# GpSimd's residual of six batches placed behind the scan steps, and bias rows made in the stage of the norms

## What was changed

GpSimd waits until all batches are normalised, does the residual of batches 0 and 1 at full width, and that of batches 2 to 7 in 24 pieces of 128x256, each released by a step of the scan's `h_in`. The eight operations of the bias rows move to VectorE's steps of batches 2 to 6 in the stage of the norms.

```diff
@@ -328,6 +329,8 @@
         SWEEP_STEPS = SWEEPS * SEG_LEN
+        RES_FULL = 2
+        RES_ALL = RES_FULL + 2 * (B - RES_FULL)
         N_IN_SCAN = SWEEP_STEPS - 1
@@ -459,11 +462,34 @@
             for b in range(B - 3, B):
                 second(b, b % 2)
             pool.wait_ge(rstd2_done, B)
-            for b in range(0, B):
-                pool.wait_ge(z2_done, b + 1)
-                g.tensor_tensor(h_all[:, b, :, :], h_all[:, b, :, :], row(R_GA, b), ALU.mult).then_inc(res_chain, 1)
-                pool.wait_ge(res_chain, b + 1)
-                g.tensor_tensor(h_all[:, b, :, :], h_all[:, b, :, :], x_all[:, b, :, :], ALU.add).then_inc(res_done, 1)
+            parts = [0]
+
+            def residual(b, first, cols):
+
+                part = (slice(None), b, slice(first // P, (first + cols) // P), slice(None))
+                parts[0] += 1
+                g.tensor_tensor(h_all[part], h_all[part], row(R_GA, b)[:, 0:cols // P, :], ALU.mult).then_inc(res_chain, 1)
+
+            def residual_add(b, first, cols):
+
+                part = (slice(None), b, slice(first // P, (first + cols) // P), slice(None))
+                pool.wait_ge(res_chain, parts[0])
+                g.tensor_tensor(h_all[part], h_all[part], x_all[part], ALU.add).then_inc(res_done, 1)
+
+            pool.wait_ge(z2_done, B)
+            for b in range(RES_FULL):
+                residual(b, 0, 512)
+                residual_add(b, 0, 512)
+            step = 0
+            for b in range(RES_FULL, B):
+                for half in range(2):
+                    step += 1
+                    pool.wait_ge(step_in, min(step, SWEEP_STEPS))
+                    residual(b, 256 * half, 256)
+                for half in range(2):
+                    step += 1
+                    pool.wait_ge(step_in, min(step, SWEEP_STEPS))
+                    residual_add(b, 256 * half, 256)
 
 
             def prepare_x1(n):
@@ -500,7 +526,7 @@
-            pool.wait_ge(res_done, B)
+            pool.wait_ge(res_done, RES_ALL)
@@ -758,6 +784,29 @@
...
+            def bias_rows(b):
+
+                if b == 2:
+                    dve.wait_ge(in_late, 64)
+                    chain(v.tensor_copy(bg_part[:, 0, :], bg3[:, :]))
+                    v.tensor_tensor(bg_rest[:, 0, :], bg3[:, :], bg_part[:, 0, :], ALU.subtract).then_inc(bg_chain, 1)
+                elif b == 3:
+                    dve.wait_ge(bg_chain, 1)
+                    chain(v.tensor_copy(bg_part[:, 1, :], bg_rest[:, 0, :]))
+                    v.tensor_tensor(bg_rest[:, 1, :], bg_rest[:, 0, :], bg_part[:, 1, :], ALU.subtract).then_inc(bg_chain, 1)
+                elif b == 4:
+                    dve.wait_ge(bg_chain, 2)
+                    v.tensor_scalar_mul(bg_mix[:, :], bg_part[:, 0, :], ident[0:3, 0:1]).then_inc(bg_chain, 1)
+                    v.tensor_copy(bg_part[:, 2, :], bg_rest[:, 1, :]).then_inc(bg_chain, 1)
+                elif b == 5:
+                    dve.wait_ge(bg_chain, 4)
+                    v.scalar_tensor_tensor(out=bg_mix[:, :], in0=bg_part[:, 1, :], scalar=ident[0:3, 1:2], in1=bg_mix[:, :],
+                                           op0=ALU.mult, op1=ALU.add).then_inc(bg_chain, 1)
+                elif b == 6:
+                    dve.wait_ge(bg_chain, 5)
+                    v.scalar_tensor_tensor(out=bg_rows[:, :], in0=bg_part[:, 2, :], scalar=ident[0:3, 2:3], in1=bg_mix[:, :],
+                                           op0=ALU.mult, op1=ALU.add).then_inc(bg_done, 1)
+
             def spread_h(b, par):
                 dve.wait_ge(in_x, 16 * 3)
                 dve.wait_ge(h_done, b + 1)
@@ -768,6 +817,7 @@
                 if has_ahead:
                     spread(lambda j: x_all[:, b + 2, j, :], stats1[:, par], spread1)
                 shift(b, par, has_ahead)
+                bias_rows(b)
                 spread_h(b, par)
 
             dve.wait_ge(in_x, 16 * 3)
@@ -800,17 +850,6 @@
                                        rs[:, 1, 1, j:j + 1], mr[:, 1, 1, j:j + 1], ALU.mult, ALU.add)
             done.then_inc(z2_done, 1)
 
-            dve.wait_ge(in_late, 64)
-            chain(v.tensor_copy(bg_part[:, 0, :], bg3[:, :]))
-            chain(v.tensor_tensor(bg_rest[:, 0, :], bg3[:, :], bg_part[:, 0, :], ALU.subtract))
-            chain(v.tensor_copy(bg_part[:, 1, :], bg_rest[:, 0, :]))
-            chain(v.tensor_tensor(bg_rest[:, 1, :], bg_rest[:, 0, :], bg_part[:, 1, :], ALU.subtract))
-            chain(v.tensor_copy(bg_part[:, 2, :], bg_rest[:, 1, :]))
-            chain(v.tensor_scalar_mul(bg_mix[:, :], bg_part[:, 0, :], ident[0:3, 0:1]))
-            chain(v.scalar_tensor_tensor(out=bg_mix[:, :], in0=bg_part[:, 1, :], scalar=ident[0:3, 1:2], in1=bg_mix[:, :],
-                                         op0=ALU.mult, op1=ALU.add))
-            v.scalar_tensor_tensor(out=bg_rows[:, :], in0=bg_part[:, 2, :], scalar=ident[0:3, 2:3], in1=bg_mix[:, :],
-                                   op0=ALU.mult, op1=ALU.add).then_inc(bg_done, 1)
             for g in range(GROUPS):
                 dve.wait_ge(delta_out, g + 1)
                 v.tensor_scalar(drive[:, g * T:(g + 1) * T], bank[:, PROJ_B[g], :], small_rep[:, S + P:S + P + 1],
@@ -1039,7 +1078,7 @@
-            dve.wait_ge(res_done, B)
+            dve.wait_ge(res_done, RES_ALL)
```

More of the change, by code:

```diff
@@ L215, in adaln_block @@
         bg_done = sem("bg_done")
+        bg_chain = sem("bg_chain")
         small_done = sem("small_done")
```

## What the kernel has to compute

```python
# x: 8 batches of 512 tokens of 128 features; sa, ca, ga, sb, cb, gb: rows made from cond
h = _layernorm(x) * (1 + ca) + sa
x = x + ga * attn(h)          # attn(h) = (scan states @ C) * gate + h
h = _layernorm(x) * (1 + cb) + sb
x = x + gb * ffn(h)           # 32 routed experts and 8 zero experts, top 6
...
# inside attn, xn = _layernorm(h) * ln_gamma + ln_beta
delta = sigmoid(xn @ w_delta + b_delta)
B_t = xn @ w_in + b_in
gate = sigmoid(xn @ w_gate + b_gate)
h_new = tanh(h * d_t @ A + b_t)      # one per token, in order
```

## Where the time went without the edit

| what | value |
|---|---|
| time, median of 3 runs (lowest, highest) | 429.1 us (429.06, 429.23) |
| the profiled execution: own time, span | 429.11 us, 427.4 us |
| busy in the span: PE, DVE, ACT, POOL | 386.6, 298.6, 247.2, 244.2 us |
| mean granted TensorE clock, share of full speed | 0.958 |
| granted clock, 42 to 59 us and 59 to 66 us | 0.85, 0.64 |
| granted clock, 66 to 97 us | 1.00 |
| busy from 42 to 59 us: PE, DVE, ACT, POOL | 6.60, 16.34, 3.13, 16.45 us |
| busy from 66 to 79 us: PE, DVE, ACT, POOL | 13.00, 9.28, 7.73, 0.00 us |

### Profiler output for the unedited kernel

One profiled execution on the slowest core, in us unless ns is written; L12 is line 12 of the kernel. 1 busy time (PEld: TensorE's weight loads), 2 busy tenths in 40 slices (PEclk: granted clock), 3 DMA queues, 4 the chain that ended last, 5 costly groups with the idle time before them and its releaser, 6 DMA issues.

```text
span 427.4 us, 6241 instructions
## 1 busy us (share of the span) xinstructions
PE 386.6 (90%) x1817; PEld 297.3 (70%) x1817; DVE 298.6 (70%) x767; ACT 247.2 (58%) x464; POOL 244.2 (57%) x271
## 2 busy tenths in 40 slices
PE   8476549999829999999999999999999999999995
PEld 5332248776518778778878877888787787788883
DVE  4997966626516976695697669568766966867763
ACT  4798216433607575667657566755766576565551
POOL 5687980002206775676568567655755776476562
PEclk9779869999976999999999999999999999999999
DMA  8790000000079269419804941990495199059500
GB/s 232 129 182 1 1 0 2 0 2 0 2 161 209 56 129 201 96 56 222 173 25 113 216 98 44 223 185 25 102 220 105 32 224 195 25 120 219 113 2 25
DMA packets 33738, 44.47 MB, mean 104 GB/s; under 512 B 2397, under 2 KB 15904, under 8 KB 33704
## 3 DMA queue, kind: packets, MB, share of 16 engines
q1 hardware_dynamic: 33688, 44.07, 49.3%
q10 hardware_dynamic: 16, 0.00, 0.0%
HBM read 41.43 MB, written 2.64 MB: 103 GB/s over the span
## 4 chain that ended last, share of the span: by engine, by line
PE 79%; ACT 6%; DVE 6%; DMA 4%; POOL 2%; issue 1%; SPq 1%; POOLq 0%; DVEq 0%; ACTq 0%
PE bank L1270 22%; PE bank L1272 21%; PE bank L1271 21%; PE bank L1170 3%; PE bank L1191 2%; ACT h_all L537 2%; ACT xn_all L545 2%; PE bank L1266 2%; PE bank L1207 2%; DMA x_all<-in_L_attn_x_dram 2%; DMA x_all<-kept_w 2%; PE bank L1254 2%; PE bank L1165 2%; PE bank L1185 1%; DVE xn_all L799 1%
## 5 line engine op out<-in xcount | busy, mean ns | idle before, releaser
L494 POOL TENSOR_TENSOR act_lo<-gu_raw,act_hi 128x512 fp32r<-128x512 f32 x127 | 165.0, 1304 | 116.1 <-ACT act_hi L645 109.5
L993 DVE TENSOR_TENSOR bank<-gu_raw,bank 128x512 f32<-128x512 f32 x128 | 88.4, 691 | 76.1 <-PE bank L1272 38.6
L1270 PE MATMUL bank<-h_hi,w_hi 128*128 128x512 f32 x256 | 105.7, 413 | 8.3 <-DVE gu_raw L1001 8.3
L645 ACT ACTIVATE act_hi<-gu_raw 128x512 fp32r<-128x512 f32 x128 | 80.2, 627 | 54.9 <-DVE gu_raw L1001 51.4
L652 ACT ACTIVATE gu_raw<-bank 128x512 f32<-128x512 f32 x128 | 75.6, 592 | 62.5 <-PE bank L1272 62.4
L1272 PE MATMUL bank<-h_hi,w_lo 128*128 128x512 f32 x256 | 102.2, 399 | 0.0
L1271 PE MATMUL bank<-h_lo,w_hi 128*128 128x512 f32 x256 | 102.2, 399 | 0.0
L1270 PEld LDWEIGHTS bank<-h_hi,w_hi 128*128 128x128 f32 x256 | 48.7, 190 | 21.4 <-DVE gu_raw L1001 8.7
L1272 PEld LDWEIGHTS bank<-h_hi,w_lo 128*128 128x128 f32 x256 | 48.7, 190 | 11.7
L1271 PEld LDWEIGHTS bank<-h_lo,w_hi 128*128 128x128 f32 x256 | 48.7, 190 | 10.2
L1270 PE MATMUL bank<-act_hi,w_hi 128*128 128x512 f32 x128 | 51.4, 402 | 0.6 <-POOL act_lo L494 0.6
(11 more groups left out here) (161 smaller groups left out, 556.9 us busy)
## 6 DMA issues: line engine op xcount, KB each, us to landing
x_all<-kept_w SPq DMA_DIRECT2D x16, 512.0 KB, 6.0
rows_room<-kept_w SPq DMA_DIRECT2D x16, 512.0 KB, 10.7
scan_in<-kept_w SPq DMA_DIRECT2D x16, 512.0 KB, 14.3
route_own<-kept_w SPq DMA_DIRECT2D x16, 512.0 KB, 13.8
x_all<-in_L_attn_x_dram SPq DMA_DIRECT2D x4, 512.0 KB, 7.0
gu_raw<-_L_ffn_gate_up_proj_dram SPq DMA_DIRECT2D x4, 512.0 KB, 9.7
rows_room<-kept_w SPq DMA_DIRECT2D x8, 256.0 KB, 7.2
out_dram<-dn_raw SPq DMA_DIRECT2D x8, 256.0 KB, 2.3
```

Source lines behind the costliest of these rows:

```text
L494: g.tensor_tensor(act_lo[:, p % 4, :], act4[:, p % 4, :], act_hi[:, p % 4, :].bitcast(F32), ALU.subtract).then_inc(lo_done, 1)
L645: a.activation(act_hi[:, slot, :], act4[:, slot, :], ACT.Identity).then_inc(hi_done, 1)
L993: v.tensor_tensor(bank[:, UP_B[p % 4], :], silu_g[:, p % 2, :], bank[:, UP_B[p % 4], :], ALU.mult).then_inc(gated_done, 1)
L1270: mm(dst, w_hi[:, which, pair, :], hi, start=first, stop=False)
```

## Timing with the edit

Run time went down by 2.7%.

The changed kernel takes 416.93 us (median of 5 runs, 416.59 to 420.09) against 429.1 us before: a ratio of 0.9726, 95% interval 0.9697 to 0.9756. It is 12.2 us faster.

A forecast was written before the change was run, and what follows sets the result against it. VectorE, held by GpSimd's residual, was taken to bound the kernel between last norm and scan. Gains of 10.2 (scan start) and 1.7 (first steps) less 0.5 (bias rows) and 0.3 (c_batch) made 11.1 us: 418.0 us, range 415.8 to 421.0.

The forecast's parts named there:

- The hold on VectorE: Last norm to scan: VectorE held until GpSimd's residual operation ends; freed, the norm ends 4 us earlier.
- The start of the scan: Between last norm and scan: drive's second half ends at 48.4 instead of 58.6 us, 10.2 us won.
- The first steps: First four scan steps: 5.6 instead of 7.36 us, h_in not held and TensorE's clock kept, 1.7 us won.
- The costs: Added time: 0.5 us for bias-row operations in the norms, 0.3 us for the scan step with c_batch.
- the step with c_batch: Scan step with the large c_batch operation: the only one that a residual piece overruns, for 0.3 us.
- The way to the second delta: Between last norm and drive: ScalarE's second delta ends at about 47.7 instead of 51.68 us.
- The way to the other side: Scan: pieces overrun, every h_in waits, 24 steps each 0.6 us longer, 14.4 us, time 432.4 us; chance of slower 0.03.

The follow-up runs named there:

- the repeated run: The changed kernel, unaltered, run once more: 416.42 us (median of 4), ratio to before 0.9709.

## Review

### Why the prediction was right, and where its sizes were off

The main cause: VectorE's work between the last norm and the scan was held by GpSimd's residual, operation by operation. With the residual taken out of the old kernel and nothing else changed (its results then lack ga and x), the kernel took 415.97 us instead of 429.2 in the same set of runs; the last norm fell from 5.18 to 1.11 us, the eight small bias-row operations from 10.3 to 2.4 us. The change gets the same by doing the residual at other times: 429.1 to 416.93 us.

**The hold on VectorE.** The prediction read 5.18 us for four operations, and 1.3 us for each of eight on 3x128 elements, as VectorE waiting for GpSimd. Right. With the bias rows put back alone, the same small operations took 0.21 to 0.34 us where GpSimd was idle and 1.24 to 1.40 us where it did a full-width operation. The Trainium skill, page "SBUF — State Buffer", section "Who interferes with whom", has the rule: VectorE and GpSimd share a second pair of ports, and of a VectorE operation with two SBUF inputs (or in a two-port mode) and a GpSimd operation that reads SBUF, the second to start is blocked for the whole of the first. These traces agree, and also where it doesn't apply: drive reads its large input from PSUM, and took 0.75 us both with GpSimd busy beside it (the changed kernel) and with GpSimd idle (the old kernel without its residual).

**The start of the scan.** Forecast: drive, the operation that the scan waits for, ends at 48.4 instead of 58.6 us, before the cost of the bias rows. Measured: 48.59 us, and 47.73 in the repeated run. The step that was mis-sized is the way from the end of the last norm to ScalarE's second delta. It was taken over from the old trace at 4.83 us, where TensorE ran its transposes and projections with a granted clock of 0.65 (46 to 49 us), after 3.5 us without work. In the two profiles of the changed kernel it took 4.62 and 4.18 us, with a granted clock of 0.70 and 0.88 from 42 to 46 us, so 0.2 and 0.65 us more was won than forecast. In two variants of the changed kernel, one with the whole residual in one go behind the norm and one with the pieces left out, the clock was 1.00 there and it took 3.75 us.

**The first steps.** Forecast: 7.36 to 5.6 us for the first four, since h_in isn't held and TensorE keeps its clock. Measured: 5.72. Both reasons are seen in the scan: the first h_in fell from 1.19 to 0.39 us, and the granted clock was 0.50 from 58 to 62 us before and 1.00 from 49 us on after. TensorE's idle time ahead of the first seed fell from 6.87 to 0.75 us. With the bias rows left in their old place it was idle for 4.01 us, had a clock of 0.50 behind that, and lost 1.15 us in three steps. The Trainium skill, page "TensorE: Matmul & The Clock Gate", section "What's actually happening", has it that an idle TensorE falls back to 1.2 GHz; by that rule, the trace agrees: 0.50 is half of 2.4 GHz. Ahead of the scan TensorE did not keep its clock in every execution: from 42 to 46 us it was 1.00 before, 0.70 and 0.88 in the two profiles of the changed kernel.

**The costs.** Forecast: 0.5 us for the bias rows in the norms and 0.3 us for the step with c_batch. From VectorE's first statistics to GpSimd's last operation for the reciprocal roots the stage of the norms took 35.16 us before, and 35.83 and 35.78 us in the two profiles of the changed kernel: 0.6 to 0.7 us more. Two other kernels without bias rows in that stage took 35.43 and 35.47 us, so the cost is not known better than 0.3 to 0.7 us. In the step with c_batch h_in was held for 0.32 us, as forecast, but the step had slack and only 0.09 us was lost. The pieces of 0.73 us fit with 0.2 us to spare, as forecast. Leaving them out changed the scan from 35.18 to 35.09 us.

**The sum.** The forecast of 418.0 us was 1.1 us too high. The way to the second delta, 0.2 to 0.65 us, and the 0.2 us of the c_batch step point that way; the first steps, 0.1 us, and perhaps the bias rows point the other. The rest can't be given to a term: from the last tanh to the end of the span the profiles of all eight runs took between 330.5 and 333.5 us (331.2 before), and the first transfer of x landed at times that differ by 0.95 us. That the sum came so close is in part luck.

**The way to the other side.** It named pieces that overrun a step and make every h_in wait, at 0.6 us a step. Except in the one step with c_batch the pieces didn't overrun, and where GpSimd's operations were longer than the gap it didn't come about either. With the whole residual run at full width without waiting for any step, operations of 1.27 us against a gap of 1.0 us, only the first h_in was held, by 0.56 us; after it the steps kept 1.41 us, and the kernel took 417.97 us. The hold went both ways: once h_in had been pushed to the end of a GpSimd operation, it kept its 0.40 us each time, and GpSimd's next operation stretched to 1.34 and 1.46 us.

**What each part is worth.** The prediction summed both parts. With the bias rows left in place the kernel took 421.33 us; with the residual left in place 422.61 us; with both moved 416.93 us, and 416.42 in the repeated run; before, 428.25 to 429.2 us. The bias-row move is worth 4.4 to 4.9 us only because two batches of the residual still run in that stretch: with no residual there, the old place cost nothing (415.97 us). Not starting the residual until the last norm is done is worth 4.6 us once the bias rows are moved: 422.61 us in its old place, 417.97 us in one go behind the norm. The cutting into 24 released pieces is worth 0.5 us of scan. Whether starting it still later, behind the bias rows, would make their move needless was not tried.

### What to carry to other kernels

When tiny operations of one engine all last as long as one operation of another, they are being held: compare the duration of the same shape where the other engine is idle, and price the stretch by that. A chain of small operations is costly beside a busy GpSimd, since each link can pay for one whole operation of it, as the eight here did (10.3 instead of 2.4 us). The steady loop here, whose period of 1.41 us is longer than GpSimd's operation of 1.27 us, paid once and then ran free; a loop with a shorter period was not measured. Look first at when the background work starts, and only then at how finely it is cut.

### What the runs showed that was not expected

- A periodic VectorE operation (0.40 us every 1.41 us) and back-to-back GpSimd operations (1.27 us) fell into step after one hold of 0.56 or 0.57 us; seen in two kernels, with the old residual (0.97 us for the first h_in, then 0.40) and with the new one at full width (0.95, then 0.40).
- Two profiles of one program differed by 3.9 us in span (418.1 and 414.2 us): 2.34 us in the wait for a transfer (11.94 against 9.60 us), 0.44 us between the norm and the first tanh, with a granted clock of 0.70 against 0.88 there, and 0.42 us ahead of that. In the longer one the issue of two later transfers of the same burst took 3.94 us instead of 1.29; why wasn't found.
